# A layer of convolution, two norms and a recurrent block: three stages of a tick pipeline start one tick earlier, and a join of statistics four ticks later

### What is the reference?

```python
# x: 128 images, 128 channels, 56 x 56
x = x + conv(_ln_c(x), conv_W)          # norm over channels, then a 3-tap convolution on rolled, folded images
t = _to_tokens(x)                       # 128 images x 3136 tokens x 128 channels
t = t + ffn(_ln_t(t), W, V, gamma, beta)
x = _from_tokens(t, x)

def ffn(x, W, V, gamma, beta):
    z = einsum('bti,hi->bth', x, W)
    z = (z - mean(z)) * rsqrt(var(z) + 1e-5) * gamma + beta   # statistics over all images and tokens
    # then, token after token: y = sigmoid(z_t + y @ V.T)
```

### What was edited?

The first norm's spread, the convolution, the squares of its result, the second norm, its low part, the projection and the z statistics all move one tick closer to the first squares. The rounds that make the inverse deviations stay where they are, and so do the sums of the second norm (LAG_SUMS1 = 15). Separately, the z statistics of 14 steps are held in two buffers, and their join (bn_aggr) moves from the tick of their last step to four ticks later.

```diff
@@ -42,14 +42,14 @@
 STEPS = PAIRS * TPI
 
 LAG_SUMS = 1
-LAG_NORM = 13
-LAG_CONV = 14
-LAG_SQ1 = 15
+LAG_NORM = 12
+LAG_CONV = 13
+LAG_SQ1 = 14
 LAG_SUMS1 = 15
-LAG_U = 27
-LAG_ULOW = 27
-LAG_Z = 30
-LAG_STATS = 30
+LAG_U = 26
+LAG_ULOW = 26
+LAG_Z = 29
+LAG_STATS = 29
 TICKS = STEPS + LAG_STATS
 FIRST_SCALED = TICKS - 2
 XHSLOTS = 3
@@ -59,6 +59,7 @@
 OWN_ROW = 16
 AGG = 2
 TURNS = PAIRS // AGG
+JOIN_AT = 3
 
 FILL = 8
 PIECED = 2
@@ -190,7 +191,7 @@
         xs = carve(XSLOTS * 2 * TOK).rearrange("p (s i t) -> p s i t", s=XSLOTS, i=2)
         uh = carve(USLOTS * 2 * TN // 2).bitcast(F16).rearrange("p (k i t) -> p k i t", k=USLOTS, i=2)
         ul = carve(USLOTS * 2 * TN // 2).bitcast(F16).rearrange("p (k i t) -> p k i t", k=USLOTS, i=2)
-        zstat = carve(AGG * TPI * 6).rearrange("p (n k) -> p n k", k=6)
+        zstat = carve(2 * AGG * TPI * 6).rearrange("p (b n k) -> p b n k", b=2, k=6)
         zpart = carve(2 * 2 * AGG * TPI).rearrange("p (b k n) -> p b k n", b=2, k=2)
         zturn = carve(2 * TURNS).rearrange("p (k n) -> p k n", k=2)
         zfirst = carve(2 * TURNS).rearrange("p (n k) -> p n k", k=2)
@@ -815,19 +816,17 @@
                 ins.then_inc(s_u, 1)
 
             def batch_stats(t):
-                at = t.n % (AGG * TPI)
+                turn, at = t.n // (AGG * TPI), t.n % (AGG * TPI)
 
                 if at == 0:
-                    at_least(dve, s_agg, t.n // (AGG * TPI))
+                    at_least(dve, s_agg, turn - 1)
                 dve.wait_ge(s_z, 2 * t.n + 1)
-                dve.bn_stats(zstat[:, at, :], zbank[0][:, 0:TN]).then_inc(s_bn, 1)
-
-            def join_first(t):
-
-                if t.n % (AGG * TPI) == AGG * TPI - 1:
-                    turn = t.n // (AGG * TPI)
-                    dve.wait_ge(s_bn, t.n + 1)
-                    dve.bn_aggr(zfirst[:, turn, :], zstat[:, :, :].rearrange("p n k -> p (n k)")).then_inc(s_agg, 1)
+                dve.bn_stats(zstat[:, turn % 2, at, :], zbank[0][:, 0:TN]).then_inc(s_bn, 1)
+
+            def join_first(turn):
+
+                dve.wait_ge(s_bn, (turn + 1) * AGG * TPI)
+                dve.bn_aggr(zfirst[:, turn, :], zstat[:, turn % 2].rearrange("p n k -> p (n k)")).then_inc(s_agg, 1)
 
             def join_sums(turn):
 
@@ -854,8 +853,9 @@
                     low_part(tn)
                 if tz.live:
                     batch_stats(tz)
-                    join_first(tz)
-                    if tz.n % (AGG * TPI) == 1 and tz.n > 1:
+                    if tz.n % (AGG * TPI) == JOIN_AT and tz.n > JOIN_AT:
+                        join_first(tz.n // (AGG * TPI) - 1)
+                    if tz.n % (AGG * TPI) == JOIN_AT + 1 and tz.n > JOIN_AT + 1:
                         join_sums(tz.n // (AGG * TPI) - 1)
                 norm_step(j, 3)
                 if tc.live:
@@ -901,10 +901,11 @@
             def v(i):
                 return vec[:, i:i + 1]
 
+            join_first(TURNS - 1)
             join_sums(TURNS - 1)
             dve.wait_ge(s_agg, TURNS)
             dve.wait_ge(s_turn, TURNS)
-            squared = zstat[:, 0:6, :].rearrange("p n k -> p (n k)")[:, 0:TURNS]
+            squared = zstat[:, TURNS % 2, 0:6, :].rearrange("p n k -> p (n k)")[:, 0:TURNS]
             step(dve.tensor_reduce(zsum[:, :], zturn[:, :, :], mybir.AxisListType.X, ALU.add))
             step(dve.tensor_scalar(zsum[:, :], zsum[:, :], 1.0 / (B * TOK), None, ALU.mult))
             dve.sem_inc(s_bnok, 1)
```

### Where does the old version spend its time?

One profiled execution on the slowest core, in us unless ns is written; L12 is line 12 of the kernel. 1 busy time (PEld: TensorE's weight loads), 2 busy tenths in 40 slices (PEclk: granted clock), 3 DMA queues, 4 the chain that ended last, 5 costly groups with the idle time before them and its releaser, 6 DMA issues. The chain is left out here.

```text
span 2555.3 us, 50148 instructions; the slowest of 8 cores (2547.8 to 2555.3 us)
## 1 busy us (share of the span) xinstructions
PE 2438.2 (95%) x17838; PEld 1001.9 (39%) x17838; DVE 2175.9 (85%) x3535; ACT 2079.8 (81%) x3800; POOL 2128.4 (83%) x1217
## 2 busy tenths in 40 slices
PE   4899999999999999999999999999999999799996
PEld 1333333333333333333333333333333333366664
DVE  4788888888888888898888888888888888789995
ACT  3788888888888888888888888888888887577774
POOL 5798999899989998999989998999899986454444
PEclk8999999999999999999999999999999999899998
DMA  8978778887878877878897788777888872635522
GB/s 204 244 179 228 197 200 197 227 210 201 200 204 210 199 197 194 224 192 202 202 248 196 194 197 230 194 198 199 219 201 202 202 217 81 199 104 203 203 102 102
DMA packets 82093, 498.57 MB, mean 195 GB/s; under 512 B 9848, under 2 KB 18092, under 8 KB 67756
## 3 DMA queue, kind: packets, MB, share of 16 engines
q1 hardware_dynamic: 81844, 495.31, 74.0%
HBM read 437.27 MB, written 51.69 MB: 191 GB/s over the span
## 5 line engine op out<-in xcount | busy, mean ns | idle before, releaser
L389 POOL TENSOR_TENSOR arena<-arena 128x896 f32<-128x896 f32 x440 | 920.3, 2091 | 165.5 <-ACT arena L642 165.1
L572 POOL TENSOR_TENSOR arena<-arena 128x896 f16<-128x896 f32 x448 | 854.6, 1908 | 23.1 <-ACT arena L654 18.2
L1006 PE MATMUL banks<-arena,cw_all 64*128 64x448 f16 x7056 | 750.2, 354 | 1.0 <-DVE arena L802 0.7
L802 DVE TENSOR_TENSOR arena<-arena,banks 128x896 f32<-128x896 f32 x448 | 482.5, 1077 | 177.5 <-PE banks L1006 176.1
L1021 PE MATMUL banks<-arena,wc_h 128*128 128x448 f16 x1792 | 486.3, 353 | 10.7 <-ACT banks L662 5.8
L813 DVE SCALAR_TENSOR_TENSOR arena<-arena,banks 128x896 f32<-128x896 f32 x448 | 482.9, 1078 | 8.7 <-PE banks L994 8.3
L1006 PEld LDWEIGHTS banks<-arena,cw_all 64*128 64x128 f16 x7056 | 312.3, 94 | 408.0 <-issue 145.8
L1038 PE MATMUL banks<-arena,sel_pair 128*32 128x448 f32 x896 | 425.6, 557 | 36.2 <-DVE arena L389 18.5
L618 ACT CAST arena<-banks 128x448 f16<-128x448 f32 x448 | 235.0, 525 | 266.2 <-DVE banks L789 264.8
L642 ACT ACTIVATE arena<-arena 128x896 f32<-128x896 f32 x448 | 420.7, 940 | 25.7 <-DMA arena<-r 22.0
L624 ACT ACTIVATE arena<-arena 128x896 f32<-128x896 f32 x448 | 427.2, 953 | 2.5 <-DVE arena L802 2.5
(11 more groups left out here) (140 smaller groups left out, 2916.9 us busy)
## 6 DMA issues: line engine op xcount, KB each, us to landing
arena<-x SPq DMA_DIRECT2D x64, 1792.0 KB, 10.9
arena<-r SPq DMA_DIRECT2D x124, 784.0 KB, 18.6
arena<-x SPq DMA_DIRECT2D x64, 1344.0 KB, 16.3
arena<-r SPq DMA_DIRECT2D x132, 448.0 KB, 13.0
arena<-r SPq DMA_DIRECT2D x124, 336.0 KB, 16.3
x_dram<-arena SPq DMA_DIRECT2D x8, 3136.0 KB, 22.2
arena<-x_dram SPq DMA_DIRECT2D x4, 6272.0 KB, 23.8
out_x<-arena SPq DMA_DIRECT2D x4, 6272.0 KB, 19.9
```

What stands on the lines that cost most here:

```text
L389: eng.tensor_tensor(low, low, two_steps(k + TN, up_at(t)), ALU.add).then_inc(s_fold, 1)
L572: pool.tensor_tensor(ul[:, t.n % USLOTS], xs[:, t.pair % XSLOTS, :, TN * t.g:TN * (t.g + 1)], uh[:, t.n % USLOTS], ALU.subtract).then_inc( ...
L802: dve.tensor_tensor(v, v, cbank[:, :, 0:TN], ALU.add).then_inc(s_x1, 1)
L1006: return pe.matmul(cbank[:, i, 0:TN], w[half, tap, :], rows, start=first, stop=last)
```

### How long did it take before?

| | |
|---|---|
| time, median of 3 runs | 2555.72 us (2555.32 to 2594.39) |
| profiled execution | 2557.1 us, span 2555.3 us |
| cores | 2547.8 to 2555.3 us, granted TensorE clock 0.986 to 0.991 |
| PE busy | 2438.2 us, 95% of the span |
| DVE busy | 2175.9 us, 85% |
| POOL busy | 2128.4 us, 83% |
| ACT busy | 2079.8 us, 81% |
| pass A | up to about 2216 us |

### Faster or slower?

Change in run time: +12.8%.

| | before | after |
|---|---|---|
| median | 2555.52 us (4 runs; 2555.7 us beside the runs below) | 2883.62 us (2882.08 to 2887.75, 4 runs) |
| ratio to before | | 1.1282, 95% interval 1.1243 to 1.1322 |
| spans by core | 2547.8 to 2555.3 us | 2873.9 to 2880.5 us |
| granted TensorE clock | 0.986 to 0.991 | 0.940 to 0.953 |
| first spread of pass A to the last | 50.17 to 2169.66 us | 49.51 to 2492.15 us |

The kernel became 12.8% slower, 328 us, and 323 us of that lie between the first and the last spread of pass A.

A forecast was written before the change was run, and what follows sets the result against it. TensorE bounds the first pass at about 4.6 us a tick. Some 64 rounds with 4.5 us more (288 us), plus half of about 110 us for the clock, less under 5 us and a little for backlog: 2880 us, range 2770 to 2980.

The forecast's parts named there:

- The path: First pass: GpSimd's round work hangs on ScalarE's squares after TensorE's tick, so it can't win back the 4.7 us later start.
- The rival: GpSimd's backlog dissolves in the stall, its round ends early enough, only the shorter drain shows: 2551 us; within 2%, chance 0.05.
- a smaller backlog: GpSimd and ScalarE start each round with less queued work; a little was taken off the forecast time.
- The stall: TensorE's wait for GpSimd's round: 37.5 us a round where it was 33.0; some 64 rounds with 4.5 us more, 288 us.
- no slack was left: Before the change, GpSimd's last instruction of a round already held TensorE's spread back 53 times, for 38.8 us in all.
- the release: Delay from the end of GpSimd's last instruction of a round to TensorE's start, counted as 0.45 us a round.
- The clock: Idle of over 4 us each round lowers TensorE's granted clock: at most some 1.7 us a round, about 110 us; half counted.
- The small gains: One tick less at the end, and the moved join of the z statistics, give back under 5 us.
- The shorter drain: One tick less at the end; with the moved join it gives back under 5 us.

### Why was the prediction right, and which of its terms were mis-sized?

**The cause.** The inverse deviations of both norms come from GpSimd once in seven ticks, and TensorE's spreads (the matmuls that lay these deviations over the channels at the start of each tick) now ask for them one tick earlier, before they are there. In the kernel after the spread waits 63 times, 3.7 us each, 233.7 us in all. With all new lags kept, but the first step of each pair reading a constant so that the wait stands one tick later, the kernel took 2529.9 us in place of 2883.6 us: the misplaced wait costs 354 us, more than the whole loss of 328 us. One early spread is enough for it: with only the first norm's group moved, the cores of the die that ran at the changed kernel's clock had a median span of 2875.8 us.

**The path: right.** The forecast was that GpSimd could not win the stall back, since its work is tied to squares that ScalarE makes after TensorE's tick. The trace shows it: in the kernel after, GpSimd stands idle 445.3 us ahead of its fold of squares for ScalarE, against 165.1 us before, and the five ticks outside the stall and the one behind it changed by 0.11 us together. From the start of TensorE's second tick ahead of the stalled one to the end of GpSimd's last instruction it took 18.4 us, and between the same two points in the kernel before 18.6 us (means of 54 rounds; the forecast went by 18.9 us of one round). The rival, a backlog that dissolves in the stall, did not come about: TensorE waited in 63 rounds. The forecast also took off a little, some 14 us by its sum, for a smaller backlog. What comes nearest to it are eight rounds with an idle time of 1.85 us in place of 4.2 us, and they are part of the mean below.

**The stall: somewhat too large.** The prediction added 4.5 us to each round for it, 288 us. It measured 3.79 us a round in the changed kernel, in the mean. With the stall filled by other matmuls, so that only the wait remained, the kernel took 2795.0 us, 265 us above the one with the wait moved back (2529.9 us). The step that failed is the reading that TensorE had already waited for GpSimd before, so that no slack was left. The weight load's 0.73 us of idle time stands in nearly every tick and is no wait of the matmul; in the kernel before the tick began 0.45 us after GpSimd had ended, while a real wait, as the kernel after shows it, ends 0.06 us after it. So 0.4 us of slack were there, and the release costs 0.06 us and not 0.45. This accounts for 0.4 us of each round, some 25 us of 64 rounds, about as much as the term was too large.

**The clock: the right mechanism, counted too small.** About 110 us were named as the full size, and half of it, 55 us, was counted; it measured 89 us. Behind an idle time of 4.2 us TensorE comes to a granted clock of 0.50, its lower level of 1.2 GHz, and the tick behind the stall took 6.25 us in the mean in place of 4.78. Filling the stall with 22 matmuls kept the clock at 1.00, 2.4 GHz, brought this tick to 4.63 us and gave 89 us back. The Trainium skill, in "TensorE: Matmul & The Clock Gate", Part 1, says that the engine falls to half its clock after idling and comes back with sustained work. The trace agrees: in the round shown the first spread behind the stall takes 0.55 us and the same one a tick later 0.36 us.

**The small gains: too small.** The shorter drain and the moved join were to bring under 5 us together. With the join alone moved, all lags as before, the kernel took 2535.8 us, a gain of 20 us, because VectorE no longer has it in a tick in which the instructions for the inverse deviations already fill it: TensorE had waited 0.67 us for VectorE behind it, and that tick took 5.28 us in place of 4.80. The lags without the misplaced wait bring another 6 us (2535.8 to 2529.9), which is about one tick of 4.6 us; that it is this tick was not tested by itself.

The sum as measured: 2555.7 - 20 (join) - 6 (the other lags) + 265 (stall) + 89 (clock) = 2884 us. This sum closes by its making, since each term is the difference of two runs. The forecast came within 4 us of it (2880), and that was luck, as its terms erred against each other: the stall was too large by 23 us and the small gains too small by 21, while the clock was too small by 34 and the 14 us taken off for a backlog have no term of their own.

### What carries over to other kernels?

Before a stage of a software pipeline is moved closer to its source, look up when the value that it reads is really ready, in the tick where it is read first; a value made once in seven ticks can have its full latency exposed in that one tick, on the engine that sets the pace (3.7 us here), and each such stall can also cost the clock of the tick behind it (89 us here). Read slack from the gap between the producer's end and the consumer's start, and from idle time of the matmul and not of its weight load. When a change has several parts, run them apart: here a gain of 26 us was hidden under a loss of 354 us, and a kernel with the join moved and the old lags (2535.8 us) was faster than both.

### What did the runs show of the hardware that was not expected?

- The clock followed the idle time round by round. In the kernel after, behind idle times of 4.2 us (48 rounds), the granted clock over the next tick was 0.59 to 0.77 in the mean. In 30 of them the very first matmul already took 0.54 us or more in place of 0.36; in 13 it still took 0.36 us, and the longer matmuls came after it. Behind idle times of 1.85 us (eight rounds) the clock stayed at 1.00.
- At the end of pass A, in the kernel before, after 2.43 us of idle time the first matmuls still took 0.54 us for a pair, the full speed, and longer ones (0.93 us for a pair) came after them.
- With 22 matmuls whose results nobody reads, over 3.75 us of the stall, the granted clock stayed at 1.00, although 0.55 us of idle time was left.
- A semaphore wait that is really blocked is released 0.06 us after GpSimd's instruction ends by the profile (1308.71 to 1308.77 us).
- VectorE's clamp of 64 x 448 values (L783) took 1.73 us in the round shown (0.44 to 2.27 us over its 66 times), where the product of 128 x 448 values just ahead of it took 0.62 us; what stretches it was not tried.
